# Gathers two blocks further ahead: the order of GpSimd's gathers and adds in a mixture-of-experts stage

## The chip, the cores and the metric

The kernel runs on one core of a Trainium2 chip. The metric is the device time of one execution in microseconds, lower is better; the time of a kernel is the median over its runs. A profile is of one execution, and its times within the execution are microseconds from the start of the span.

## What is computed

One layer of a gated cross-attention block with a feed-forward part of eight experts, for 8 sequences of 256 tokens with 256 features (2048 tokens):

```
x = x + tanh(g_xattn) * attention(layernorm(x), context)      # 8 heads, causal
x = x + tanh(g_ffn)   * moe(layernorm(x))

def moe(xt):                      # xt: 2048 tokens x 256
    topv, topi = top_k(xt @ Wg.T, 2)          # two of eight experts per token
    w = softmax(topv)
    h = silu(xt @ W1[e].T + b1[e]) * (xt @ W2[e].T + b2[e])   # 512 wide
    eo = h @ W3[e].T + b3[e]
    out = sum over the two chosen e of  w * eo
```

## The kernel before

The program has two stages. The first (attention, for one sequence after another) also splits the expert weights into two fp16 parts, writes x after attention to the output in DRAM, and writes the normalized tokens as rows of 264 words into a DRAM table `token_rows`. Then the router assigns each of the 4096 token-expert pairs a slot in one of 39 blocks of 128 slots (`BLOCKS`), each block of one expert.

The second stage, which the change touches, goes through the 39 blocks. The work of block i runs through five engines, each with its own list of instructions written out by hand:

- **GpSimd** gathers the 128 rows of the block from `token_rows` into one of four buffers `xg` (`gather`, L663 to L668: an indirect DMA that counts up `xg_in`; the profile names the buffer region_x).
- **TensorE** transposes the block (`turn_in`, L892 to L898, which waits for `xg_in` and for the earlier block's copy), multiplies by W1 and W2 (`gv_mul`, 12 products of 512 columns), transposes h (`turn_h`, L914), and multiplies by W3 (`y_mul`, 12 products of 256 columns). The function that issues products of both is at L700.
- **ScalarE** copies the transposed block out (`turn_out`, L537), applies silu (L525), copies h's high part (L531) and scales the result by the slot's gate (`gate`, L543) into one of two buffers `y_out`; `gate` of block i waits until the add of block i-2 has landed.
- **VectorE** copies the gate's column (L1273), adds the biases (L1277), forms h (L1286, L1290) and adds the last bias (`y_out`, L1295).
- **GpSimd** adds the 128 rows of the result to the output in DRAM (`add_rows`, L670 to L677, the DMA at L675: an indirect DMA that accumulates). It waits for `yo_done` (this block's `gate`) and for `added`, the landing of the add before it: two adds may never be under way at a time, since both may touch one row.

The engines meet by semaphores alone. TensorE's order per block i is `gv_mul(i)`, `turn_h(i-1)`, `turn_in(i+1)`, `y_mul(i-2)`. Blocks 2 to 37 are a hardware loop of nine turns of four blocks on TensorE (L942) and on VectorE (L1313); at each turn the sequencers branch and load the expert numbers of the next blocks into registers (a TENSOR_LOAD of L267). GpSimd's list of this stage has no loop and is written out whole.

GpSimd's order before the change is four gathers, and then for every block i `gather(i+4)` and `add_rows(i)`. A gather of block k with k > 3 waits on `v_half` until block k-4 has been through VectorE's bias addition, which is the last reading of the buffer that the gather overwrites.

Of the kernel before, what the change touches and what calls it, by code (L numbers as in the profile page):

```python
# [44 lines left out]
BLOCKS = (TOPK * N + E * (P - 1)) // P  # L45
# [30 lines left out]
def flamingo_kernel(nc, x, y, g, wattn, bcol, brow, wgate, wffn, bffn, consts, out):  # L76
    ctx = ExitStack()
    with ctx:
# [152 lines left out]
        def begun(count):  # L231

            return not isinstance(count, int) or count > 0
# [337 lines left out]
        def _(pool):  # L571
# [91 lines left out]
            def gather(i, q):  # L663
                if begun(i - 3):
                    pool.wait_ge(v_half, i - 3)
                pool.indirect_dma_start(xg[q], None, rows,  # L666
                                        bass.IndirectOffsetOnAxis(ap=idx_g[:, i:i + 1], axis=0),
                                        ).then_inc(xg_in[q], 16)  # L668

            def add_rows(i, q):  # L670
                pool.wait_ge(yo_done, i + 1 + CREDIT)
                if i > 0:
                    pool.wait_ge(added, i * 16)
                    pool.sem_inc(stood_alone, 1)
                pool.indirect_dma_start(out_flat, bass.IndirectOffsetOnAxis(ap=idx_s[:, i:i + 1], axis=0),  # L675
                                        yo[q][:, :], None, bounds_check=N - 1, oob_is_err=False,
                                        compute_op=ALU.add).then_inc(added, 16)  # L677
# [2 lines left out]
            pool.wait_ge(gates_stored, 16)  # L680
            pool.wait_ge(base_stored, 16 * B)
            pool.wait_ge(idx_done, 4)
            for i in range(4):
                gather(i, i)

            for i in range(BLOCKS):
                if i + 4 < BLOCKS:
                    gather(i + 4, i % 4)
                add_rows(i, i % 2)
            pool.wait_ge(added, 16 * BLOCKS)  # L690

# [674 lines left out]
```

## Time and profile before

| | |
|---|---|
| median of 3 runs | 425.04 us (424.52 to 425.92) |
| the profiled execution | 424.86 us, its span 422.7 us |
| TensorE matmul busy | 313.6 us, 74% of the span |
| VectorE busy | 274.0 us, 65% |
| GpSimd busy | 216.7 us, 51% |
| ScalarE busy | 204.0 us, 48% |
| share of 16 DMA engines, GpSimd's queue | 13.9% |

The share of busy time is an average over two stages that are limited in different ways. The stage with the blocks begins at about 203 us with the first gather and ends with the span, so it is a little over half of it.
### The profile page before, as it was taken

What the parts mean: (1) busy time and instruction counts of PE and PEld (TensorE: products, weight loads), DVE (VectorE), ACT (ScalarE), POOL (GpSimd) and SP (SyncE); (2) the same over time, 40 slices, a digit from 0 to 9 for tenths busy, and PEclk for the clock granted to TensorE, in tenths of its full rate; (3) what the DMA queues carried; (4) which work ended last, traced back from release to release, by engine and by line L of the source; (5) the groups of instructions that cost most, each with busy time, mean ns of one, the idle gap of its engine ahead of it and who ended that gap; (6) DMA issues with size and microseconds to landing.
All of it is one profiled execution on the core that took longest, in us unless ns stands there. A gap on an engine that the chain in (4) does not pass through costs nothing. (4 is left out here: it accounts for less than half of the span.)

```text
span 422.7 us, 8957 instructions
## 1 busy us (share of the span) xinstructions
PE 313.6 (74%) x2844; PEld 216.7 (51%) x2867; DVE 274.0 (65%) x557; ACT 204.0 (48%) x334; POOL 216.7 (51%) x163
## 2 busy tenths in 40 slices
PE   0686888769778875320489899988989898989940
PEld 0464667657666653210256566655556565656530
DVE  4553989899898887589066556656565555656440
ACT  4266588969777766110234344534343434444330
POOL 6045747849675763316314455646464545464421
PEclk9958999999999999555599999999999999999995
DMA  7947366664745750194103323233232323232210
GB/s 238 256 170 175 99 179 172 208 176 149 194 151 159 152 189 26 50 397 130 53 13 44 59 41 50 42 50 53 45 51 44 62 39 60 50 50 41 39 15 0
DMA packets 28933, 44.10 MB, mean 104 GB/s; under 512 B 6544, under 2 KB 23056, under 8 KB 28784
## 3 DMA queue, kind: packets, MB, share of 16 engines
q1 hardware_dynamic: 21424, 34.36, 27.0%
q0 software_dynamic: 7488, 9.48, 13.9%
q8 instruction: 12, 0.20, 0.2%
q14 instruction: 9, 0.07, 0.1%
HBM read 29.04 MB, written 9.37 MB: 91 GB/s over the span
## 5 line engine op out<-in xcount | busy, mean ns | idle before, releaser
L675 POOL DMA_INDIRECT out<-y_out,scatter_rows x39 | 61.8, 1584 | 91.3 <-ACT y_out L543 54.7
L700 PE MATMUL ps<-ffn_w_hi,region_x 128*128 x312 | 100.0, 383 | 10.9 <-issue 9.7
L700 PE MATMUL ps<-ffn_w_lo,region_x 128*128 x156 | 59.6, 382 | 0.0
L1273 DVE COPY slot_gate<-region_x 128x1 f32 x39 | 6.0, 154 | 82.3 <-PE ps L700 82.3
L700 PE MATMUL ps<-ffn_w_hi,region_w 128*128 x312 | 57.5, 273 | 0.2 <-DVE region_w L1290 0.2
L591 POOL TENSOR_TENSOR ffn_w_lo<-region_w,ffn_w_hi 128x1024 f16<-128x1024 f32 (+1 forms) x24 | 51.8, 2162 | 8.6 <-ACT region_w L394 8.6
L700 PEld LDWEIGHTS ps<-ffn_w_hi,region_x 128*128 128x128 f16 x312 | 30.7, 98 | 46.4 <-issue 14.6
L531 ACT ACTIVATE region_w<-ps 128x512 f16<-128x512 f32 x39 | 23.3, 596 | 64.6 <-PE ps L914 64.6
L666 POOL DMA_INDIRECT region_x<-token_rows,gather_rows x39 | 41.4, 1063 | 19.9 <-issue 11.0
L1277 DVE SCALAR_TENSOR_TENSOR region_w<-ps,region_a 128x512 f32<-128x512 f32 x78 | 50.3, 686 | 0.5
L543 ACT ACTIVATE y_out<-region_w,slot_gate 128x256 f32<-128x256 f32 x39 | 19.8, 508 | 47.2 <-DVE region_w L1295 37.3
L700 PE MATMUL ps<-ffn_w_lo,region_w 128*128 x156 | 42.5, 273 | 0.0
L537 ACT ACTIVATE region_x<-ps 128x512 f16<-128x512 f16 x39 | 23.1, 593 | 25.0 <-PE ps L897 24.6
L581 POOL TENSOR_TENSOR rs<-ve,minus_half 128x2 f32<-128x2 f32 x16 | 11.8, 751 | 43.9 <-DVE ve L969 43.9
L700 PEld LDWEIGHTS ps<-ffn_w_hi,region_w 128*128 128x128 f16 x312 | 30.5, 98 | 3.5 <-issue 0.5
L429 ACT ACTIVATE region_a<-ps 128x1536 f32<-128x1536 f32 x16 | 23.2, 1450 | 15.9 <-PE ps L761 15.7
L1286 DVE TENSOR_TENSOR region_w<-region_w 128x512 f32<-128x512 f32 x39 | 27.1, 694 | 2.8 <-ACT region_w L525 2.3
L1009 DVE RECIPROCAL rden<-ps 128x256 f32<-128x256 f32 x16 | 28.0, 1749 | 0.5 <-PE ps L779 0.5
L1290 DVE TENSOR_TENSOR region_w<-ps,region_w 128x512 f16<-128x512 f32 x39 | 26.6, 681 | 1.1 <-ACT region_w L531 1.1
L525 ACT ACTIVATE region_w<-region_w 128x512 f32<-128x512 f32 x39 | 24.6, 630 | 2.9 <-DVE region_w L1277 2.9
L393 ACT ACTIVATE ffn_w_hi<-region_w 128x1024 f16<-128x1024 f32 (+1 forms) x24 | 25.1, 1046 | 0.0
L394 ACT ACTIVATE region_w<-region_w 128x1024 f32<-128x1024 f32 x24 | 25.0, 1043 | 0.0
(154 smaller groups left out, 676.4 us busy)
## 6 DMA issues: line engine op xcount, KB each, us to landing
region_w<-in_wffn SPq DMA_DIRECT2D x24, 512.0 KB, 4.4
region_a<-in_bffn SPq DMA_DIRECT2D x1, 5120.0 KB, 14.4
region_a<-in_y SPq DMA_DIRECT2D x8, 256.0 KB, 4.1
region_a<-q_hi SPq DMA_DIRECT2D x16, 128.0 KB, 3.0
region_a<-k_hi SPq DMA_DIRECT2D x16, 128.0 KB, 3.6
out<-region_x SPq DMA_DIRECT2D x8, 256.0 KB, 5.1
token_rows<-x2h SPq DMA_DIRECT2D x8, 256.0 KB, 2.2
region_x<-in_x SPq DMA_DIRECT2D x1, 1792.0 KB, 12.2
```

Source lines behind the costliest of these rows:

```text
L393: act.activation(w_hl[HI][:, bass.ds((b * WC + buf) * WE, WE)], raw, ACT.Copy, scale=WS)
L394: act.activation(raw, raw, ACT.Copy, scale=WS).then_inc(whi_done, 1)
L525: act.activation(gv[:, 0:F], gv[:, 0:F], ACT.Silu).then_inc(silu_done, 1)
L531: act.activation(hT[q][HI], hTp, ACT.Copy).then_inc(hT_hi, 1)
L591: pool.tensor_tensor(w_hl[LO][:, bass.ds(c, WE)], region_w[:, buf * WE:(buf + 1) * WE], w_hl[HI][:, bass.ds(c, WE)], ALU.subtract).then_in ...
L666: pool.indirect_dma_start(xg[q], None, rows, bass.IndirectOffsetOnAxis(ap=idx_g[:, i:i + 1], axis=0),).then_inc(xg_in[q], 16)
L675: pool.indirect_dma_start(out_flat, bass.IndirectOffsetOnAxis(ap=idx_s[:, i:i + 1], axis=0), yo[q][:, :], None, bounds_check=N - 1, oob_is ...
L700: mm = pe.matmul(dst, left(a, k), right(c, k), start=(n == 0), stop=(n == 3 * kts - 1))
L1009: dve.reciprocal(rden[:, :], uden(b, g)[:, T:2 * T]).then_inc(rden_done, 1)
L1277: dve.scalar_tensor_tensor(out=gv[:, m * F:(m + 1) * F], in0=gvp[q][:, m, :], scalar=1.0 / WS, in1=region_a[:, bass.ds(e * EB + m * F, F)] ...
L1286: dve.tensor_tensor(hh, gv[:, 0:F], gv[:, F:2 * F], ALU.mult).then_inc(h_done, 1)
L1290: dve.tensor_tensor(hT[q][LO], hTp, hT[q][HI], ALU.subtract).then_inc(hT_done, 1)
```

## The change

Six gathers are issued ahead of the first add instead of four, and in the loop each add now stands before its gather, which is that of block i+6 instead of block i+4:

```
             pool.wait_ge(idx_done, 4)
-            for i in range(4):
-                gather(i, i)
+            for i in range(6):
+                gather(i, i % 4)
 
             for i in range(BLOCKS):
-                if i + 4 < BLOCKS:
-                    gather(i + 4, i % 4)
                 add_rows(i, i % 2)
+                if i + 6 < BLOCKS:
+                    gather(i + 6, (i + 2) % 4)
             pool.wait_ge(added, 16 * BLOCKS)
```

The four buffers, the waits inside `gather` and `add_rows`, and the lists of all other engines stay as they are.

On GpSimd, at the start of the stage with the blocks, where region_x is the gather's buffer, out the output in DRAM, and the waits of an instruction stand in brackets:

```order
 L666 DMA region_x<-token_rows,gather_rows 128x264 [waits base_stored,idx_done,gates_stored,rows_stored]
 L666 DMA region_x<-token_rows,gather_rows 128x264 x3
-L666 DMA region_x<-token_rows,gather_rows 128x264 [waits v_half]
+L666 DMA region_x<-token_rows,gather_rows 128x264 [waits v_half] x2
 L675 DMA out<-y_out,scatter_rows 2048x256 [waits yo_done]
 L666 DMA region_x<-token_rows,gather_rows 128x264 [waits v_half]
```

Before, five gathers (blocks 0 to 4) stood ahead of the add of block 0, and now six do; from there on gathers and adds alternate in both, so every gather from block 5 on has moved ahead of exactly one add.

On GpSimd, at the end of the same stage:

```order
 L675 DMA out<-y_out,scatter_rows 2048x256 [waits yo_done,added]
 L666 DMA region_x<-token_rows,gather_rows 128x264 [waits v_half]
-L675 DMA out<-y_out,scatter_rows 2048x256 [waits yo_done,added]
-L666 DMA region_x<-token_rows,gather_rows 128x264 [waits v_half]
-L675 DMA out<-y_out,scatter_rows 2048x256 [waits yo_done,added] x5
+L675 DMA out<-y_out,scatter_rows 2048x256 [waits yo_done,added] x6
 L78 UNCONDITIONAL_BRANCH [waits added]
```

The last gather (block 38) stood between the adds of blocks 33 and 34 and now stands between those of 32 and 33, so six adds follow each other at the end where five did.

## Rows read from the trace of the kernel before

**Rows 1.** Waits from 216.5 to 398.5 us: engine, line, releaser: us, times, longest.
```profile
PE ps L700 <- issue: 9.7, 9, 1.3
PEld ps L897 <- DMA region_x<-token_rows,gather_rows: 7.2, 15, 1.3
PE ps L897 <- DMA region_x<-token_rows,gather_rows: 3.7, 7, 1.1
```
**Rows 2.** Windows, the nine loop turns: length, PE, PEld, DVE, ACT, POOL busy, clock.
```profile
256.12:276.34 20.22, 18.76 (x128) 12.06 (x129) 12.64 (x26) 8.68 (x17) 10.84 (x9) 1.00 0.32 52
...
sum 181.91, PE 168.31 PEld 108.55 DVE 109.58 ACT 76.50 POOL 91.59; mean PE 18.70 PEld 12.06 DVE 12.18 ACT 8.50 POOL 10.18
```
**Rows 3.** Timeline of VectorE, two blocks inside a loop turn: start, duration.
```profile
263.59 0.15 DVE L1273 COPY slot_gate<-region_x 128x1 f32 x1 [1.44 <-PE ps L700]
268.15 0.15 DVE L1273 COPY slot_gate<-region_x 128x1 f32 x1 [1.49 <-PE ps L700]
```
**Rows 4.** Timeline of GpSimd: adds (L675), gathers (L666), idle time before each, releaser.
```profile
223.97 1.63 POOL L675 DMA_INDIRECT out<-y_out,scatter_rows  x1 [8.68 <-ACT y_out L543]
228.66 1.60 POOL L675 DMA_INDIRECT out<-y_out,scatter_rows  x1 [1.76 <-DMA out<-y_out,scatter_rows]
...
240.08 0.99 POOL L666 DMA_INDIRECT region_x<-token_rows,gather_rows  x1 [0.30 <-issue]
...
265.60 0.99 POOL L666 DMA_INDIRECT region_x<-token_rows,gather_rows  x1 [0.30 <-issue]
268.43 1.59 POOL L675 DMA_INDIRECT out<-y_out,scatter_rows  x1 [1.83 <-DMA out<-y_out,scatter_rows]
270.32 1.35 POOL L666 DMA_INDIRECT region_x<-token_rows,gather_rows  x1 [0.30 <-issue]
```
**Rows 5.** DMA issues: median us from issue to landing of the gathers.
```profile
region_x<-token_rows,gather_rows POOLq DMA_INDIRECT x39, 2.9
```
**Rows 6.** Timeline of TensorE's weight loads: `turn_in` of blocks 8, 10 and 14.
```profile
243.99 0.32 PEld L897 LDWEIGHTS ps<-ident,region_x 128*128 128x128 f16 x4
...
253.72 0.32 PEld L897 LDWEIGHTS ps<-ident,region_x 128*128 128x128 f16 x4
...
273.48 0.23 PEld L897 LDWEIGHTS ps<-ident,region_x 128*128 128x128 f16 x4 [0.54 <-DMA region_x<-token_rows,gather_rows]
```
**Rows 7.** TensorE's sequencer: `turn_in`'s register step (L893) and the step after `y_mul` (L901).
```profile
L893 PEldq FUSED_REGOPS  x1: 42/42/42, 242.3 to 242.3; - x1
L901 PEldq ALU_OP  x1: 32/32/32, 244.0 to 244.0; - x1
```
**Rows 8.** TensorE's sequencer: branch at the ends of two loop turns.
```profile
L942 PEldq COMPARE_BRANCH  x1: 208/208/208, 254.5 to 254.5; - x1
...
L942 PEldq COMPARE_BRANCH  x1: 207/207/207, 274.6 to 274.6; - x1
```
**Rows 9.** Timeline of TensorE: first product of `gv_mul` after those two loop ends.
```profile
256.12 0.39 PE L700 MATMUL ps<-ffn_w_hi,region_x 128*128 x1 [0.60 <-issue]
...
276.34 0.39 PE L700 MATMUL ps<-ffn_w_hi,region_x 128*128 x1 [1.15 <-issue]
```
**Rows 10.** Timeline of GpSimd: adds held by adds, then the adds at the end.
```profile
309.48 1.59 POOL L675 DMA_INDIRECT out<-y_out,scatter_rows  x1 [1.83 <-DMA out<-y_out,scatter_rows]
311.37 1.36 POOL L666 DMA_INDIRECT region_x<-token_rows,gather_rows  x1 [0.30 <-issue]
314.04 1.59 POOL L675 DMA_INDIRECT out<-y_out,scatter_rows  x1 [1.32 <-DMA out<-y_out,scatter_rows]
...
385.45 1.59 POOL L675 DMA_INDIRECT out<-y_out,scatter_rows  x1 [3.30 <-ACT y_out L543]
...
390.22 1.59 POOL L675 DMA_INDIRECT out<-y_out,scatter_rows  x1 [1.89 <-DMA out<-y_out,scatter_rows]
...
405.74 1.55 POOL L675 DMA_INDIRECT out<-y_out,scatter_rows  x1 [4.11 <-ACT y_out L543]
...
413.18 1.55 POOL L675 DMA_INDIRECT out<-y_out,scatter_rows  x1 [2.00 <-issue]
```

## The prediction

> **What bounds the kernel now.** The chain that ended last breaks off after a few steps at the last adds, so I read the stage with the blocks piece by piece: first the waits inside it, then windows over the nine loop turns, then the timelines of GpSimd and TensorE, last TensorE's sequencer.
>
> In the loop TensorE is the busy engine: 168.31 of 181.91 us, at a granted clock of 1.00 in every turn (one is shown) [rows 2], so no clock is to be won. It waits for two things only: for the landing of a gather ahead of `turn_in`, 3.7 us in 7 waits (7.2 us in 15 as its weight loads see it), and for "issue", nothing that the profile shows, 9.7 us in 9 waits, one at each loop end [rows 1]. Between loop ends, without a wait, a block takes 268.15 - 263.59 = 4.56 us [rows 3]. The 36 blocks of the loop would take 36 x 4.56 = 164.2 us at that pace and take 181.91 [rows 2]: 17.7 us are lost, on average 2.0 in a turn.
>
> Why are gathers late? The gather of block k now follows the add of block k-5. The add of block 9 starts at 268.43, gather 14 behind it at 270.32 [rows 4], and it lands about 2.9 us later [rows 5], at 273.2. `turn_in` of block 14 starts at 273.48, after 0.54 us of waiting for it [rows 6]. So there is a loop through three engines: add, gather, TensorE's and the others' work on the block, add. It has no slack.
>
> The second loss seems to have another cause, but I take it to be the same one. TensorE's sequencer runs ahead of the engine. At 242.3 it stands before `turn_in` of block 8 [rows 7], which the engine reaches 1.7 us later, at 243.99, without a wait [rows 6]. But it is through with `y_mul`, the next piece, only at 244.0 [rows 7]: gather 8, issued at 240.08 [rows 4], lands at about 243.0, and 1.0 us is what the sequencer then needs for `y_mul`. At a loop end this costs time. `turn_in` of block 14 is let go at 273.48 [rows 6]; the branch comes at 274.6 [rows 8], the load behind it, and the next product starts at 276.34 after 1.15 us of idle time [rows 9]. In the turn before, `turn_in` (253.72) did not wait [rows 6], the branch came 0.8 us after it instead of 1.1, and the idle time was 0.60 us [rows 8, 9]. The sequencer's lead is what hides the loop end, and the gather takes that lead away even where the engine itself is not held.
>
> **The change part by part.**
>
> Gathers from block 5 on are issued one add earlier. Gather 14 takes the place of gather 13 at 265.60 [rows 4] and lands at about 268.5, 4.5 us before the engine wants it and some 2.7 us before the sequencer does. It cannot be held on `v_half` there: the add ahead of it needs `y_out` of its block, which VectorE does behind the bias addition that releases `v_half`.
>
> Gather 5 moves ahead of the add of block 0 and does wait, for block 1. The add's 8.68 us of idle time [rows 4] hide that and the 1.0 to 1.4 us of issuing. Cost 0; without that cover it would be that issue time, once. No instruction and no byte is added, and SP's queue is empty in this stage.
>
> TensorE's waits for gathers go: between 3.7 us and 7.2 us [rows 1]. I take 6.5: the lower number leaves out the start of each wait, hidden under the modelled end of a matmul, and the upper one counts a little of the ordinary distance 15 times.
>
> The loop ends: the trace of before has none with the full lead. From below the gain is 0 (they stay), from above all that is left, 17.7 - 6.5 = 11.2 us. I take all: with the sequencer 1.7 us ahead at `turn_in`, `y_mul` issued in 1.0 and branch to next product taking 276.34 - 274.6 = 1.74 us [rows 8, 9], the product could start 1.0 us after `turn_in`, and the engine needs about 1.5 us from there to the end of `y_mul`.
>
> The Trainium skill weighs in here. Its page Advanced Engine Details and Errata, section Sequencer Loop, says that an engine instruction is pushed into the engine's queue and waits for its semaphore there, while others are read and queued behind it. By that a late gather would hold the engine only, the loop ends would stay, and the sum would be the 6.5 us alone (rival 1). The sequencer's rows speak against it here: its step after `y_mul` follows the landing of the gather, not its own pace [rows 7].
>
> **What is late next.** If TensorE gives up all 17.7 us, the adds bind, and that takes part of it back. Each waits for the landing of the one before. Nineteen adds were released by that landing with a gather between, from 228.66 - 223.97 = 4.69 us [rows 4] to 390.22 - 385.45 = 4.77 [rows 10]; their mean distance is 4.71. The shortest is 314.04 - 309.48 = 4.56 [rows 10], TensorE's own pace. As the upper end I take the mean distance of all adds, those included that waited for TensorE: (413.18 - 223.97) / 38 = 4.98 [rows 4, 10]. At the end, without gathers, two distances take 413.18 - 405.74 = 7.44 us, 3.72 each [rows 10].
>
> So the add of block 36, now at 405.74 [rows 10], would come by TensorE's pace at 405.74 - 17.7 = 388.0. By the adds it comes after 33 distances with a gather and three without: 223.97 + 33 x 4.71 + 3 x 3.72 = 390.6. The later one counts: 15.1 us earlier than now. Behind it nothing changes. At 4.56 a distance TensorE's 388.0 would decide (17.7 gained); at 4.98 the adds come at 399.5 (6.2 gained). The mean of nineteen is the value to take.
>
> **Sum.** Span 422.7 - 15.1 = 407.6; the profiled execution would go from 424.86 to 409.8. It lies 0.2 under the median of the runs, so the forecast is 425.04 - 15.1 = 409.9, rounded to **410.0 us**. A change under 0.3% (1.3 us) could not be told from none.
>
> **Rivals.**
>
> 1. *Only the visible waits go.* The loop ends cost what they cost now, because branch and load don't hide. For: even the turn without a held `turn_in` lost 0.60 us there. Against: the two loop ends above. 425.04 - 6.5 = 418.5 us. Chance 0.20.
>
> 2. *The adds don't bind.* Their distance is 4.56 or less when nothing else waits. For: 314.04 - 309.48 [rows 10]. Against: eighteen of nineteen were longer. 425.04 - 17.7 = 407.3 us. Chance 0.10.
>
> 3. *The stall only changes its name.* The add is the true limit of the stage already, and TensorE waits at the gathers because GpSimd gets to them late; earlier gathers then leave a TensorE that waits for `y_out` buffers. For: the mean distance of all adds, 4.98 us, is near the 4.71. Against: half the adds were not released by an add. About 425 us. Chance 0.06.
>
> 4. *Slower: the adds stretch.* The place is the distance between two adds on GpSimd. With TensorE, ScalarE and VectorE running denser, issuing or landing takes longer, ScalarE's `gate` waits for the add two blocks before, and everything behind it waits too. It decides from the distance D at which 223.97 + 33 D + 11.2 passes 405.74: D = 5.17. At 5.3 the time would be 425.04 + 33 x 0.13 = 429.3 us. For: issuing a gather already varies, 0.99 against 1.35 us [rows 4]. Against: no distance that ended with the landing of an add reached 5. The gather of 1.36 us even stands inside the shortest distance [rows 10]. Chance 0.06. The Trainium skill, page DMA: Bandwidth & Descriptors, section SWDGE vs HWDGE vs iDMA, gives a rule on this side: GpSimd writes its descriptors into rings in SBUF, from which VectorE locks it out in its two-port mode. By that rule the stretch would come from VectorE's denser work; the trace, with its shortest distance around a slow gather, does not bear it out.
>
> **How the numbers follow.** Forecast 0.58 (407.3 to 418.8 with the ends of the distance), rivals 0.20, 0.10, 0.06 and 0.06. The range is 407 to 419: the forecast's ends, rival 1, and rival 2 at its lower edge; what lies outside is rivals 3 and 4, 0.12, and what misses on either side of 1 and 2. Faster by over 0.3%: 0.58 + 0.20 + 0.10 = 0.88; within: 0.06; slower: 0.06.
>
> **What the changed profile should show.** No wait of L897 for a gather in most of the loop (some may return late, once the adds lag a block behind). "Issue" waits of TensorE at the loop ends well under 9.7 us, with branches before or near `turn_in`; if they stay near 9.7, rival 1 holds. Adds released by the add before in nearly all cases, with distances near 4.71; a mean over 5.17 would be rival 4. First add still at about 224. The prediction is wrong if the gather waits are gone and the stage is not at least 6 us shorter.

## The result

The changed kernel takes 410.51 us (median of 6 runs, 409.36 to 412.45) against 425.48 us for the kernel before beside it (6 runs): a ratio of 0.9659, 95% interval 0.9629 to 0.969. The forecast was 410.0 us.

The profiled execution took 412.45 us, the slowest of its six, with a span of 410.3 us against 422.7, 12.4 us less. What waits in the stage with the blocks now, from 216.5 to 390 us (engine, line, releaser: us, times, longest), in answer to [rows 1]:

```profile
POOL out L675 <- DMA out<-y_out,scatter_rows: 36.8, 20, 3.2
POOL out L675 <- issue: 26.1, 15, 2.1
...
POOL out L675 <- ACT y_out L543: 6.5, 1, 6.5
...
PE ps L700 <- issue: 0.3, 1, 0.3
```

No row of L897 is left: TensorE waits for no gather in this stretch. Its idle time at loop ends has gone from 9.7 to 0.3 us. On GpSimd only the first add still waits for ScalarE; the others wait for the landing of the add before. (In the 15 rows marked "issue" the profile names no releaser, but the mean distance is 4.68 us, as in the 20 others.)

How far TensorE got faster shows at VectorE's first instruction of a block, which follows `gv_mul`. The timeline of VectorE in the kernel before, blocks 2 and 38:

```profile
219.53 0.15 DVE L1273 COPY slot_gate<-region_x 128x1 f32 x1 [1.98 <-PE ps L700]
...
401.35 0.15 DVE L1273 COPY slot_gate<-region_x 128x1 f32 x1 [2.83 <-PE ps L700]
```

And in the changed kernel, blocks 2, 13, 14, 15 and 38:

```profile
220.47 0.15 DVE L1273 COPY slot_gate<-region_x 128x1 f32 x1 [1.98 <-PE ps L700]
...
270.54 0.15 DVE L1273 COPY slot_gate<-region_x 128x1 f32 x1 [1.57 <-PE ps L700]
275.19 0.15 DVE L1273 COPY slot_gate<-region_x 128x1 f32 x1 [1.66 <-PE ps L700]
279.66 0.15 DVE L1273 COPY slot_gate<-region_x 128x1 f32 x1 [1.44 <-PE ps L700]
...
385.56 0.15 DVE L1273 COPY slot_gate<-region_x 128x1 f32 x1 [1.88 <-PE ps L700]
```

36 blocks took 181.82 us and take 165.09: 16.73 us less, 4.59 us a block. The adds give part of it back. From block 38's row to the last add it was 413.18 - 401.35 = 11.83 us [rows 10], and is 400.76 - 385.56 = 15.20, 3.37 us more. GpSimd's timeline in the changed kernel, in answer to [rows 4, 10]:

```profile
224.91 1.63 POOL L675 DMA_INDIRECT out<-y_out,scatter_rows  x1 [6.47 <-ACT y_out L543]
...
262.23 1.59 POOL L675 DMA_INDIRECT out<-y_out,scatter_rows  x1 [1.72 <-DMA out<-y_out,scatter_rows]
264.12 0.99 POOL L666 DMA_INDIRECT region_x<-token_rows,gather_rows  x1 [0.30 <-issue]
266.88 1.59 POOL L675 DMA_INDIRECT out<-y_out,scatter_rows  x1 [1.77 <-DMA out<-y_out,scatter_rows]
...
379.25 1.59 POOL L675 DMA_INDIRECT out<-y_out,scatter_rows  x1 [1.90 <-issue]
383.99 1.57 POOL L675 DMA_INDIRECT out<-y_out,scatter_rows  x1 [3.16 <-DMA out<-y_out,scatter_rows]
388.72 1.55 POOL L675 DMA_INDIRECT out<-y_out,scatter_rows  x1 [3.15 <-DMA out<-y_out,scatter_rows]
393.21 1.55 POOL L675 DMA_INDIRECT out<-y_out,scatter_rows  x1 [2.94 <-ACT y_out L543]
397.22 1.55 POOL L675 DMA_INDIRECT out<-y_out,scatter_rows  x1 [2.46 <-ACT y_out L543]
400.76 1.55 POOL L675 DMA_INDIRECT out<-y_out,scatter_rows  x1 [1.99 <-issue]
```

The rows at 393.21 and 397.22, of blocks 36 and 37, name ScalarE. But ScalarE's own rows of these two blocks end over 4 us earlier (start, duration):

```profile
388.56 0.51 ACT L543 ACTIVATE y_out<-region_w,slot_gate 128x256 f32<-128x256 f32 x1 [1.50 <-DVE region_w L1295]
392.45 0.51 ACT L543 ACTIVATE y_out<-region_w,slot_gate 128x256 f32<-128x256 f32 x1 [2.90 <-DMA out<-y_out,scatter_rows]
```

So what came last for these two was the landing of the add before, as for the others.

The row at 264.12 is gather 14. It used to follow the add of block 9 and now precedes it. From the first add to the last it was 189.21 us and is 175.85: 16.73 - 3.37 = 13.36 us less. The first add came 0.94 us later in this execution (0.84 of that is there at the first gather already, 204.10 against 203.26), and behind the last add nothing changed (9.5 us); that makes the 12.4 us of the span.

The loop end behind `turn_in` of block 14, in answer to [rows 6, 8, 9]. TensorE's weight load of `turn_in`:

```profile
270.56 0.32 PEld L897 LDWEIGHTS ps<-ident,region_x 128*128 128x128 f16 x4
```

its sequencer's branch:

```profile
L942 PEldq COMPARE_BRANCH  x1: 215/215/215, 270.6 to 270.6; - x1
```

and the end of `y_mul` with the first product of the next turn:

```profile
272.09 0.27 PE L700 MATMUL ps<-ffn_w_hi,region_w 128*128 x1
272.20 0.38 PE L700 MATMUL ps<-ffn_w_hi,region_x 128*128 x1
```

The branch now comes together with `turn_in` instead of 1.1 us behind it, and the next turn's first product follows the last of `y_mul` without a gap. The row of the next turn's first block comes 4.65 us after that of the block before (275.19 - 270.54), and the one after it 4.47 us later (279.66 - 275.19). Together that is 9.12 us, twice 4.56, so this loop end costs nothing that shows. The last three still cost a little: the steps over them are 4.91, 5.10 and 4.87 us.

### The profile page after: what moved, and what is told of

It is laid out like the page before. It is cut to its first block and busy times, and to the rows that moved or that the text cites. A ratio compares the mean times of both kernels' runs of the same rounds, so it can differ in the third digit from the quotient of the medians.

```text
span 410.3 us, 8979 instructions
## 1 busy us (share of the span) xinstructions
PE 311.9 (76%) x2866; PEld 217.1 (53%) x2867; DVE 273.1 (67%) x557; ACT 203.4 (50%) x334; POOL 216.8 (53%) x163
## 5 line engine op out<-in xcount | busy, mean ns | idle before, releaser
L675 POOL DMA_INDIRECT out<-y_out,scatter_rows x39 | 62.6, 1605 | 76.7 <-DMA out<-y_out,scatter_rows 36.8
L666 POOL DMA_INDIRECT region_x<-token_rows,gather_rows x39 | 40.9, 1048 | 20.9 <-issue 10.4
```

Of the source, the lines that this page charges most:

```text
L666: pool.indirect_dma_start(xg[q], None, rows, bass.IndirectOffsetOnAxis(ap=idx_g[:, i:i + 1], axis=0),).then_inc(xg_in[q], 16)
```

## The experiments

My theory had two parts. First: a gather that lands late holds TensorE's sequencer, even where the engine is not held, and a loop end is hidden only by the sequencer's lead. Second: with the gathers early, the chain of adds sets the pace. The rivals were that the loop ends have a cause of their own, that the adds were the limit all along, and that they are no limit now. Times are medians, and the ratio is to the kernel before on the same chip, since that kernel's median went from 425.17 to 428.37 us between the chips.

| run | us | ratio (95%) |
|---|---|---|
| e1 changed, stores for adds | 406.09 | 0.9548 (0.9477 to 0.962) |
| e2 before, stores for adds | 413.5 | 0.9751 (0.9659 to 0.9844) |
| e3 changed, sequencer held | 417.14 | 0.9803 (0.9714 to 0.9892) |
| e4 seven gathers ahead | 409.73 | 0.966 (0.9577 to 0.9743) |
| e5 one gather of four early | 417.3 | 0.9764 (0.9687 to 0.9841) |
| e6 the other three early | 427.53 | 1.0014 (0.9969 to 1.0059) |
| e7 before, three loop turns | 422.04 | 0.9854 (0.9782 to 0.9927) |
| e8 changed, three loop turns | 412.96 | 0.9663 (0.9587 to 0.974) |
| e9 changed, adds of few rows | 407.65 | 0.9511 (0.9444 to 0.9578) |
| e10 eight gathers ahead | 412.59 | 0.9641 (0.9578 to 0.9703) |
| e11 changed, again | 411.77 | 0.9617 (0.9551 to 0.9682) |

**e1, e2: stores in place of adds**, in the changed kernel and in the one before:

```
                                         yo[q][:, :], None, bounds_check=N - 1, oob_is_err=False,
-                                        compute_op=ALU.add).then_inc(added, 16)
+                                        ).then_inc(added, 16)
```

> The changed kernel with plain indirect stores in place of the accumulating adds: the addition of the expert results to x is left out. Theory (after the change the chain of adds sets the pace, 4.68 us a block against TensorE's 4.56): if a store lands sooner than an add, the distances fall to TensorE's 4.56 to 4.6, the store of block 36 comes about 3 us earlier, and the last two distances shrink too: 405 to 408 us against 410.5. Rival (TensorE or the gathers still set the pace): only the last two distances shrink, 409 to 410.5 us. If the store's distance stays at 4.6 or more, the run tells nothing.

> The kernel before with plain indirect stores in place of the accumulating adds (the addition to x is left out). Theory (the gather is late because it stands behind the issue of an add that needs its block's result, not because adds land late): the waits at the landing of adds go, but gathers still land about when TensorE wants them and keep its sequencer from running ahead; most of the 9.7 us at the loop ends stay: 417 to 423 us. Rival 3 of the prediction (the adds' landing was already the limit): most of the gain of the change appears here too, 409 to 413 us.

The waits of e1, from 213 us to the end:

```profile
POOL out L675 <- ACT y_out L543: 89.3, 36, 6.5
...
POOL out L675 <- DMA out<-y_out,scatter_rows: 3.9, 2, 2.0
```

36 of 39 stores wait for ScalarE. Up to block 36 their mean distance is (389.01 - 224.97) / 36 = 4.56 us, TensorE's pace, and the store of block 36 comes at 389.01 us instead of 393.21, with the first at the same place (224.97). TensorE waits for no gather and at no loop end, and the time is at 406.09 us as the theory said. So the adds do bind in the changed kernel. The waits of e2 in the same stretch:

```profile
PE ps L700 <- issue: 6.4, 9, 1.0
...
PE ps L897 <- DMA region_x<-token_rows,gather_rows: 0.3, 1, 0.3
```

Here I expected 417 to 423 us and 413.5 was measured, much nearer to the rival's 409 to 413. The kernel before takes 425.17 us on this chip, so stores alone bring 11.7 us, where the change brings 15.0. (1.5 us of the 11.7 lie in the last two distances, 5.93 us instead of 7.44.) The loop ends stay, with 6.4 of 9.7 us, but the gathers are waited for hardly at all. A store is issued in 1.01 us and lands 2.4 us after its issue, an add in 1.59 [rows 4] and 3.8 (medians), and only the last two stores wait for the one before, so each gather behind a store comes earlier. Thus the adds' own length was a large part of why gathers came late: rival 3 was right in that. With stores on both sides the change still takes 7.4 us off (413.5 to 406.09), and loop ends are nearly all of what the trace of e2 shows to take.

**e3: hold the sequencer alone.**

```
                 if not last:
+                    if u4 == 2:
+                        pe.wait_ge(gv_mm, i + 1)
                     turn_in(i + 1, u4, n4)
```

> The changed kernel, but TensorE's turn_in in the last block of each loop turn also waits for its own gv_mul of that block, which has ended before the engine gets there: the engine is not held, only its sequencer. Theory (the loop ends cost what the sequencer's lost lead costs): branch 0.6 to 1.1 us behind turn_in as in the kernel before, 0.5 to 1.3 us idle at each of nine loop ends, 5 to 10 us in TensorE, of which up to 3 us hide behind the adds: 413 to 419 us. Rival (waits stand in the engine's queue and do not stop the sequencer; the loop ends vanished for another reason): no change, 410 to 411.5 us.

TensorE's waits:

```profile
PE ps L700 <- issue: 7.0, 9, 0.8
```

and one of its loop ends: the weight load of `turn_in`, the branch (L944 in this kernel), the next product.

```profile
255.52 0.32 PEld L897 LDWEIGHTS ps<-ident,region_x 128*128 128x128 f16 x4
```

```profile
L944 PEldq COMPARE_BRANCH  x1: 215/215/215, 256.6 to 256.6; - x1
```

```profile
258.13 0.39 PE L700 MATMUL ps<-ffn_w_hi,region_x 128*128 x1 [0.81 <-issue]
```

`turn_in` did not wait, yet the branch is back to 1.1 us behind it, all nine loop ends are idle again, 0.8 us each, and the median is 417.14 us, 6.6 above the change's. No gather and no add was touched. Some of the 6.6 us lies ahead of this stage, where executions differ: from the first gather to the last add the profiled executions took 201.5 us here (205.59 to 407.13) and 196.7 in the changed kernel (204.10 to 400.76), 4.9 us more. That is the sequencer's lead, shown by itself.

The sequencer's row of a step of `y_mul` right behind `turn_in` (L919, a semaphore instruction) says the same. In the kernel before it comes at 273.5 us, when the gather lets `turn_in` of block 14 go (273.48); in the changed kernel at 268.8, 1.8 us ahead of `turn_in` (270.56); and in e3 at 255.4, when the last product of `gv_mul` (its start is at 254.97) has gone through. The Trainium skill's rule that I weighed (Advanced Engine Details and Errata, Sequencer Loop: an instruction waits in the engine's queue while others are read) did not hold for this wait. `turn_in` has three waits in e3, and which kinds of wait hold the sequencer is not shown.

**e4, e10: seven and eight gathers ahead.** The diff for eight; for seven the numbers are 7, 7 and (i + 3) % 4:

```
-            for i in range(6):
+            for i in range(8):
...
-                if i + 6 < BLOCKS:
-                    gather(i + 6, (i + 2) % 4)
+                if i + 8 < BLOCKS:
+                    gather(i + 8, i % 4)
```

> Seven gathers ahead instead of six. Theory (adds bind, gathers are early enough): the same time, 409.5 to 411.5 us, the small idle times of the last loop ends gone. Rival (gathers are still late somewhere): faster by more than 1.5 us. Other rival (the gather's wait on v_half now holds the add behind it): slower by 1 us or more, GpSimd waiting at L666 for VectorE in nearly every block.

> Eight gathers ahead of the first add. The gather of block i+7 now stands ahead of the add of block i and waits on v_half for block i+3, one block later than that add's own result. Theory (the chain of adds sets the pace from the first add on): every add comes about 3 us later, and so does the end: 412 to 415 us, with GpSimd waiting at L666 for VectorE in most blocks. Rival (there is room behind the adds): 409.5 to 411.5 us.

Seven changes nothing that can be told (0.966 against 0.9659), though TensorE's last idle time at loop ends is gone too, as expected. With eight, two rows of GpSimd show the cost, its waits at the gathers and the first add:

```profile
POOL region_x L666 <- DVE region_w L1277: 27.4, 19, 5.8
```

```profile
227.19 1.63 POOL L675 DMA_INDIRECT out<-y_out,scatter_rows  x1 [0.30 <-issue]
```

The gathers now wait for VectorE 19 times (twice with six), with the adds queued behind. From the first gather to the last add it is 198.5 us (203.42 to 401.92) against 196.6 (203.38 to 400.01) in e11 on the same chip: 1.9 us longer, less than the 3 expected. The medians, 412.59 and 411.77, can't be told apart by their intervals, so this one stays weak.

**e5, e6: one gather of four, and the other three.** In place of the two loops of the kernel before; e6 has `!=` for `==` in both conditions:

```
+            for i in range(5):
+                gather(i, i % 4)
+
+            for i in range(BLOCKS):
+                if 0 < i and i + 4 < BLOCKS and not ((i + 4) % 4 == 2):
+                    gather(i + 4, i % 4)
+                if i + 5 < BLOCKS and (i + 5) % 4 == 2:
+                    gather(i + 5, (i + 1) % 4)
+                add_rows(i, i % 2)
```

> The kernel before, with one gather of four moved ahead by one add: those of blocks 6, 10, 14 and so on, which TensorE takes in the last block of a loop turn. Theory (a late gather costs most where the sequencer's lead must hide a loop end): nearly all of the 9.7 us at the loop ends go, the waits of the other three gathers stay or grow a little: 411 to 415 us. Rival (the gain is spread evenly over the gathers): a quarter of it, 420 to 422 us.

> The complement: three gathers of four moved ahead by one add, and that for the last block of a loop turn left where it was. Theory: the loop ends still cost 8 us or more and the waits ahead of them stay: 418 to 424 us. Rival (even spread): three quarters of the gain, 413 to 415 us.

TensorE's waits in e5 (its L899 is L897 of the others):

```profile
PE ps L899 <- DMA region_x<-token_rows,gather_rows: 4.5, 9, 0.8
```

and in e6:

```profile
PE ps L702 <- issue: 10.4, 9, 1.3
...
PE ps L899 <- DMA region_x<-token_rows,gather_rows: 5.1, 7, 1.4
```

In e5 no loop end is idle any more; only gathers are still waited for, other ones. It wins 2.4% of the change's 3.4%, less than I expected (411 to 415 us). In e6 every loop end is idle as before, and moving three quarters of the gathers wins nothing: 1.0014. That is less even than I expected (418 to 424 us). VectorE's rows show where the time goes. A turn takes 20.2 us on average in the kernel before (blocks 6 to 38), 20.3 in e6, 19.1 in e5 and 18.4 after the change. Inside a turn of e6 the steps from block to block are 4.47 to 4.56 us, and the step over the loop end is 6.2 to 6.9. So a turn that is held at its last gather and then at its end is as long as ever; that the three early gathers only wait in their buffers is my reading of it.

**e7, e8: three loop turns of twelve blocks** on TensorE instead of nine of four, in the kernel before and in the changed one:

```
-            with pe.Fori(0, (BLOCKS - 3) // 4) as j:
-                at = expert_values(mybir.EngineType.PE, wat, j * 4, 6, EW)
-                for u in range(4):
+            with pe.Fori(0, (BLOCKS - 3) // 12) as j:
+                at = expert_values(mybir.EngineType.PE, wat, j * 12, 14, EW)
+                for u in range(12):
...
```

> The kernel before with TensorE's loop in three turns of twelve blocks, so that six of nine loop ends are gone. Theory: TensorE's idle time at loop ends falls from 9.7 us to about 3.5, and part of that comes back as waits for gathers, which are as late as before: 417 to 421 us. Rival (the loop ends' idle time was really something else, a fixed cost of the stage): 424 to 426 us.

> The changed kernel with TensorE's loop in three turns of twelve blocks. Theory (its loop ends are hidden already, adds bind): no change, 409 to 411.5 us. Rival (loop ends still cost something behind the adds): faster by 2 us or more. If the longer loop body has to be fetched again at its branches, idle time at the loop ends that remain would show it.

TensorE's waits in e7:

```profile
PE ps L897 <- DMA region_x<-token_rows,gather_rows: 5.6, 9, 1.6
...
PE ps L700 <- issue: 2.7, 3, 1.7
```

Six loop ends fewer save 7.0 us of idle time in TensorE (9.7 to 2.7) and cost 1.9 us more in waits for gathers (3.7 to 5.6); the time falls by 1.5% on a chip where the kernel before takes 426.97 us, 1.9 us more than the 425.04 that the forecast starts from. Both times, 422.04 and 412.96 us, lie above what I expected (417 to 421 and 409 to 411.5) by no more than that. In the changed kernel the same edit changes nothing: 0.9663. The loop ends were a real cost before and are hidden now.

**e9, e11: adds of few rows**, and the changed kernel again beside it:

```
-                                        yo[q][:, :], None, bounds_check=N - 1, oob_is_err=False,
+                                        yo[q][:, :], None, bounds_check=N // 8 - 1, oob_is_err=False,
```

> The changed kernel, but an add takes only the rows of the first 256 of 2048 tokens, some 16 of 128 rows of a full block; the additions for the other tokens are left out. Theory (the distance of two adds grows with the rows of the add, and the short distances at the end are those of blocks that are nearly empty): distances of about 4.0 us where nothing else waits, so TensorE's 4.56 sets the pace: 404 to 407 us, and the two last distances as before, about 4.0 and 3.5. Rival of the prediction's sum (the distance is short where no gather stands between): full distances of 4.7, 409 to 411.5 us.

> The changed kernel unaltered, on the same chip as the two others, as their measure: 409 to 413 us.

The waits of e9:

```profile
POOL out L675 <- ACT y_out L543: 63.0, 33, 6.5
...
POOL out L675 <- DMA out<-y_out,scatter_rows: 6.8, 4, 1.7
```

33 adds wait for ScalarE, and up to block 36 the mean distance is (390.71 - 226.68) / 36 = 4.56 us: these adds no longer bind, though the gathers stand between as before. An add is still issued in 1.58 us, but lands 2.7 us after its issue instead of 3.8 (medians). The four runs took 405.5 to 409.5 us and those of e11 410.37 to 412.22.

The rows are not spread as I had expected, some 16 to a full block. By the router's choice, worked out from the inputs on a host, the first 256 tokens stand in the first block of each expert (0, 5, 10, 13, 19, 25, 28 and 32), 13 to 96 of them in each, and the other 31 adds write nothing. The four adds that still wait for an add stand behind blocks 5, 13, 28 and 32, with 61, 96, 69 and 75 rows. The distance behind block 36, which loses all its 23 rows, fell from 4.01 to 3.56 us.

Near-empty blocks occur in the changed kernel itself. The same choice fills blocks 4, 18, 31 and 36 with few rows and leaves 37 and 38 empty. Beside it the distance to the next add in the changed kernel's trace:

```
block             4     9    12    18    24    31    36    37   (33   34   35)
rows in it       29    45   104     5    60    34    23     0   128  128  128
distance, us   4.05  4.62  4.55  4.24  4.66  4.09  4.01  3.54  4.74 4.73 4.49
```

## Why the prediction held, and where it did not

**Gathers.** No `turn_in` behind the first waits for one, and gather 14 is issued where gather 13 was. Gather 5 waited for block 1 ahead of the first add and held nothing up. As said.

**Loop ends.** I took all 11.2 us as recoverable, on one pair of loop ends. The profile bears that out (9.7 to 0.3 us of idle time), and e3 shows by itself that a held sequencer is enough to bring them back. My split into 6.5 us for waits and 11.2 us for loop ends was no sum of two independent parts, though: e6 makes three of four gathers early, and the waits for the fourth grow (3.7 to 5.1 us) and nothing is won, and e7 turns a part of the loop ends into waits. The two belong to one loop of add, gather and TensorE, and what counts most is the one gather that stands ahead of a loop end.

**TensorE** gained 16.7 us between blocks 2 and 38, against 17.7 in the sum. The missing 1.0 us stands at the last three loop ends, where the adds lag and the gathers behind them come later: gather 34, issued at 358.26 us, lands some 0.9 us before its `turn_in` (362.02), gather 14 some 3.6 us. With seven gathers ahead (e4) it is gone: there blocks 2 to 38 take 164.2 us, which is 36 x 4.56.

**The adds bind next,** as said: e1 and e9 both show it by taking their length away. Their mean distance over the first 33 is (379.25 - 224.91) / 33 = 4.68 us, against 4.71.

**The step that failed** is the term "three without" a gather at 3.72 us. The adds of blocks 33, 34 and 35 have no gather behind them, and their distances are 4.74, 4.73 and 4.49 us, 13.96 in all instead of 11.16. I had read two short distances at the end [rows 10] as those of adds without gathers; they are those of blocks with 23 rows and none. The add of block 36 came at 393.21 instead of 390.6: 2.8 us from this term, 0.9 from the later first add, which is mostly not the change's doing, less 1.1 for the shorter distances.

**The size.** By its own span the profiled execution would have missed the forecast by 2.6 us, and it was 1.9 us slower than the median. From the first gather to the last add the stage went from 209.9 us (203.26 to 413.18) to 196.7, 13.3 less where the sum said 15.1. So that forecast and median agree to 0.5 us is partly luck; the sum was off by some 2 us of 15.

**The rivals.** 1 is refuted by the loop ends, 2 by e1, 4 by distances that did not grow. The Trainium skill's rule behind rival 4 (DMA: Bandwidth & Descriptors, SWDGE vs HWDGE vs iDMA: VectorE can lock GpSimd out of its descriptor rings) did not show here: a gather was issued in 1048 ns on average against 1063 and an add in 1605 against 1584, with VectorE's work packed closer. Rival 3 is refuted in its outcome, that nothing would be won. Its premise, that the length of the adds makes the gathers late, has a large share by e2.

## What to carry to other kernels

- An engine's sequencer can be held by a transfer that the engine itself never waits for. Compare the time of its register steps and branches with the landing of the data; if they follow the landing, the loop ends cost what the lost lead no longer hides.
- Of several late transfers, first move the one that stands ahead of a loop end. One in four brought 2.4 of 3.4%, the other three nothing.
- When a loop of waits is cut, work out the next one before claiming the gain: here a chain of adds, 0.1 us a block slower than TensorE, took back 3.4 of 16.7 us. And before taking a duration from the end of a stage, ask whether the work there is full.

## What I had not expected

- The distance of two accumulating adds depends on the rows that are really written, in the changed kernel: 4.5 to 4.8 us with 45 to 128 rows in nearly all cases, 4.0 to 4.2 with 5 to 34, and 3.5 with none.
- A plain indirect store of the same rows is issued in 1.01 us where the add takes 1.59, and lands after 2.4 us where the add takes 3.8.
- Stage one scatters: the first gather started at 202.2 us in e4 and at 206.2 us in e7, with the same program up to there. That is as much as some effects here, so parts of a span are best compared from a common event.
